# One-hot rows of the high digit: three of four made by VectorE, the fourth by GpSimd

## The chip, the cores and the metric

The kernel runs on one core of one Trainium2 chip. The metric is the device time of one execution in microseconds (us); the kernel before takes 5724.64 us, the median of three runs (5719.52 to 5729.92). The engines are TensorE (PE in the rows, its weight loads PEld), VectorE (DVE), ScalarE (ACT), GpSimd (POOL) and SyncE (SP), which here only issues DMAs.

## The reference, cut to what matters

The inputs are a table of 50,000 nodes with 128 features and 25,000 edges (src, dst). A layer norm with ReLU comes first, then two convolutions over at most four neighbours of each node, and then a second layer norm and a gated recurrent unit of five steps over the edges:

```python
h = jnp.maximum(_layernorm(x, axis=-1), 0.0)
x = x + _L0_gnn_ref(h, edge_index, ...)      # two layers: gather, sort of 4, einsum, batch norm
h = jnp.maximum(_layernorm(x, axis=-1), 0.0)
x = x + _L1_gnn_ref(h, edge_index, ...)      # 5 steps: h[col] @ W_msg.T, segment_sum, GRU
```

The first stage of the kernel does the first layer norm. Beside it, it finds for every edge how many earlier edges have the same source (its occurrence number) and how many edges each source has in all. Later stages turn these counts into ranks by which the messages of an edge are found.

## The kernel before, in words

The first stage is one block in which every engine has its own program; the engines meet only through semaphores. It goes over 49 chunks. A chunk `i` holds 1024 rows of `x` (8 for each of 128 partitions) and 512 edges, which are 4 columns `q` of 128 edges, so that edge column `j` is `4*i + q`. The source of an edge is split into a low digit (0 to 127) and a high digit (0 to 391).

For each chunk:

- VectorE writes the one-hot rows of the low digit for all four columns at once (`hot_lo`, L292), three chunks ahead of their use.
- GpSimd writes the one-hot rows of the high digit, one instruction of 128x392 for each column (`hot_hi`, L282). The rows stand in a ring of four chunks (`HR = 4`). GpSimd starts a chunk when VectorE has done the four reductions of the chunk that had the same place in the ring (`s_red`).
- TensorE transposes `hot_lo` (L441, a chunk's `turned`) and multiplies it with itself to find the pairs of equal low digits (L449, `pairs`). Then for each column: `psC`, the running count of all (low, high) pairs, grows by hot_lo x hot_hi (L475); `psL[q]` looks the count before this column up (L479) and adds the earlier edges of the same column (L482).
- ScalarE copies the transposed rows out of PSUM (`hotT`, L493), takes the square roots for the layer norm (L505, `roots`), copies the running count out after each column (`cnt_lo`, L499, `count`), and writes two normalised rows of `x` between these copies (`hb`, L514).
- VectorE picks the count of each edge from `psL[q]` by a product with its `hot_hi` row and a sum (L309, `reduce`, with a small second instruction that reads the accumulator), keeps the later pairs only (`same`, L301, `mask`), takes the layer norm's statistics (L319, `row_stats`) and moments (L326, `moments`), and makes its scale and shift (L332, L334, `columns`).

Each engine works in the order in which its code is written, and a wait holds up all that is behind it. ScalarE's order in a chunk is `kept(i + 1)`, `roots(i - 1)`, and then the four `count`s, so that the first count of a chunk stands behind the roots, and these wait for VectorE's moments of the chunk before. TensorE's `psC` of a column waits for the count of the column before (`s_run`) and for its own `hot_hi` row (`s_hot`).

Two pieces of VectorE's work come once: in chunk 0 the rows of an empty node (L339, L344, L348), and behind chunk 3 the index arithmetic for all edges (`edge_indices`, L355 to L378).

Of the kernel before, what the change touches and what calls it, by code (L numbers as in the profile page):

```python
# [8 lines left out]
ALU = mybir.AluOpType  # L9
# [12 lines left out]
NCH = NPAD // (P * RT)  # L22
LASTP = (N - (NCH - 1) * P * RT) // RT
EQ = EC // NCH
# [10 lines left out]
HR = 4  # L35
# [41 lines left out]
def build(nc, x, src, dst, conv, gru, out):  # L77
# [4 lines left out]
    def sb(name, shape, dt=F32, c=early):  # L82
        return c.enter_context(nc.sbuf_tensor(name, shape, dt))
# [4 lines left out]
    def sem(name):  # L88
        return ctx.enter_context(nc.semaphore(name))
# [26 lines left out]
    with ctx:  # L116
# [5 lines left out]
        iota_w = sb("iota_w", [P, HI], F32, ctx)  # L122
# [35 lines left out]
        s_hout = [sem("s1_h0"), sem("s1_h1")]  # L158
        s_low = sem("s1_low")
        s_hot = sem("s1_hot")  # L160
        s_hotT = sem("s1_hotT")
        s_hotc = sem("s1_hotc")
        s_same = sem("s1_same")
# [4 lines left out]
        s_red = sem("s1_red")  # L168
# [15 lines left out]
        with c1:  # L184
# [17 lines left out]
            hif = sb("hif", [P, EC], F32, c1)  # L202
# [3 lines left out]
            hot_hi = sb("hot_hi", [P, HR, EQ, HI], BF16, c1)  # L206
# [62 lines left out]
            @block.gpsimd  # L269
            def _(pool):  # L270
                nc.gpsimd.memset(edge_src[:], NPAD).then_inc(s_ms, 1)
                nc.gpsimd.iota(iw_i[:], [[1, HI]], base=0, channel_multiplier=0).then_inc(s_io, 1)
                nc.gpsimd.iota(ip_i[:], [[1, 1]], base=0, channel_multiplier=1).then_inc(s_io, 1)
                nc.gpsimd.memset(edge_dst[:], -1).then_inc(s_ms, 1)
                nc.gpsimd.memset(xb[XR][:], 0.0).then_inc(s_ms, 1)
                pool.wait_ge(s_dig, 1)
                for i in range(NCH):
                    if i >= HR:
                        pool.wait_ge(s_red, EQ * (i - HR + 1))
                    for q in range(EQ):  # L280
                        j = EQ * i + q
                        nc.gpsimd.tensor_scalar(hot_hi[:, i % HR, q, :], iota_w[:], hif[:, j:j + 1], None,  # L282
                                                ALU.is_equal).then_inc(s_hot, 1)

            @block.vector
            def _(dve):
                st = Steps(dve, s_dv)

                def ones_of_low(i):
                    if i >= HR:  # L290
                        dve.wait_ge(s_cnt, EQ * (i - HR + 1))
                    nc.vector.tensor_tensor(hot_lo[:, i % HR], iota_w[:, 0:P].unsqueeze(1).to_broadcast([P, EQ, P]),  # L292
                                            lof[:, EQ * i:EQ * (i + 1)].unsqueeze(2).to_broadcast([P, EQ, P]),
                                            ALU.is_equal).then_inc(s_low, 1)

                def mask(i):

                    dve.wait_ge(s_same, i + 1)
                    if i >= 2:
                        dve.wait_ge(s_look, EQ * (i - 1))  # L300
                    nc.vector.tensor_tensor(same[:, i % 2], psE[:], later[:].unsqueeze(1).to_broadcast([P, EQ, P]),  # L301
                                            ALU.mult).then_inc(s_mask, 1)

                def reduce(j):
                    i, q = j // EQ, j % EQ
                    dve.wait_ge(s_look, j + 1)
                    if j >= 2:
                        dve.wait_ge(s_red, j - 1)
                    nc.vector.tensor_tensor_reduce(  # L309
                        out=junk[:, j % 2], in0=psL[q][:], in1=hot_hi[:, i % HR, q, :], scale=1.0, scalar=0.0,  # L310
                        op0=ALU.mult, op1=ALU.add, accum_out=occ[:, j:j + 1]).then_inc(s_red, 1)

                def row_stats(i, t0, t1):
                    if t0 == 0:
                        dve.wait_ge(s_xin[x_buf(i)], 16 * (i // XR + 1 if i < NCH - 1 else 1))
                        if i:
                            dve.wait_ge(s_mv, RT * i)
                    for t in range(t0, t1):
                        nc.vector.bn_stats(stats[:, t, :], xb[x_buf(i)][:, t, :]).then_inc(s_st, 1)  # L319
# [82 lines left out]
                dve.sem_inc(s_dig, 1)  # L402
                for i in range(3):
                    ones_of_low(i)
                mask(0)
                for i in range(NCH):
                    for q in range(EQ):
                        if i == 0 and q == 2:
                            dve.wait_ge(s_par, 16 * 10)
                            for n in range(2):  # L410
                                nc.vector.tensor_scalar(blw[n][:], ones[:], blc[n][:, 0:1], None, ALU.mult
                                                        ).then_inc(s_blw, 1)
                        if i == 0 and q == 3:
                            dve.wait_ge(s_pbl, 2)
                            for n in range(2):
                                nc.vector.tensor_tensor(blank_p[n][:], psL[3][:, P * n:P * (n + 1)], bb[n][:], ALU.add
                                                        ).then_inc(s_bp, 1)
                            dve.wait_ge(s_bp, 2)
                            blank_rows()
                        reduce(EQ * i + q)  # L420
                        if q == 0 and i + 3 < NCH:
                            ones_of_low(i + 3)
                        if q == 1 and i:
                            columns(i - 1)
                        if q == 2 and i + 1 < NCH:
                            mask(i + 1)
                        row_stats(i, 2 * q, 2 * q + 2)
                    moments(i)
                    if i == 3:
                        edge_indices()  # L430
# [3 lines left out]
            @block.tensor  # L434
            def _(pe):
                def turned(i):
                    pe.wait_ge(s_low, i + 1)
                    if i >= 2:
                        pe.wait_ge(s_hotc, i - 1)
                    for q in range(EQ):  # L440
                        ins = nc.tensor.transpose(psT[i % 2][:, q, :], hot_lo[:, i % HR, q, :], identb[:])  # L441
                    ins.then_inc(s_hotT, 1)

                def pairs(i):
                    pe.wait_ge(s_hotc, i + 1)
                    if i:
                        pe.wait_ge(s_mask, i)
                    for q in range(EQ):
                        ins = nc.tensor.matmul(psE[:, q, :], hotT[:, i % 2, q, :], hotT[:, i % 2, q, :],  # L449
                                               start=True, stop=True)  # L450
                    ins.then_inc(s_same, 1)

                pe.wait_ge(s_dv, 10)
                turned(0)
                turned(1)
                pairs(0)
                for i in range(NCH):
                    if i + 2 < NCH:
                        turned(i + 2)
                    for q in range(EQ):  # L460
                        j = EQ * i + q
                        if q == 2 and i + 1 < NCH:
                            pairs(i + 1)
                        if i == 0 and q == 2:
                            pe.wait_ge(s_blw, 2)
                            for n in range(2):
                                nc.tensor.matmul(psL[3][:, P * n:P * (n + 1)], blw[n][:], wt[n][:], start=True, stop=True
                                                 ).then_inc(s_pbl, 1)
                        if i == 0 and q == 3:
                            pe.wait_ge(s_bp, 2)  # L470

                        pe.wait_ge(s_hot, j + 1)
                        if j:
                            pe.wait_ge(s_run, j)
                        nc.tensor.matmul(psC[:], hot_lo[:, i % HR, q, :], hot_hi[:, i % HR, q, :], start=j == 0, stop=True,  # L475
                                         skip_group_check=True).then_inc(s_cnt, 1)
                        if j >= EQ:
                            pe.wait_ge(s_red, j - EQ + 1)
                        nc.tensor.matmul(psL[q][:], hotT[:, i % 2, q, :], cnt_lo[:, j % EQ, :], start=True, stop=False)  # L479
                        if q == 0:  # L480
                            pe.wait_ge(s_mask, i + 1)
                        nc.tensor.matmul(psL[q][:], same[:, i % 2, q, :], hot_hi[:, i % HR, q, :], start=False, stop=True  # L482
                                         ).then_inc(s_look, 1)
# [1638 lines left out]
```

## Time and profile before

| | |
|---|---|
| median of three runs | 5724.64 us |
| the profiled execution, its span | 5725.79 us, 5724.0 us |
| busy share of the span: PE, DVE, ACT, POOL | 68%, 68%, 44%, 59% |
| first stage: `hot_hi` on GpSimd (L282) | 196 instructions, 269.6 us busy, 76.5 us idle before them |
| first stage: `reduce` on VectorE (L309) | 196 instructions, 108.5 us busy, 64.5 us idle before them |

How to read it: the span is the profiled execution from its first to its last instruction. Busy shares are means over several stages with different limits, so that the change, which touches the first stage alone, has to be read from that stage's stretch (the first 372 us or so). "Idle before" is the time that an engine sat still just before an instruction, and the releaser is what ended it. Instructions overlap a little at their ends: the spacing of two starts tells what an instruction costs its engine, and its duration is somewhat longer.

### The profile page before, as it was taken

To read this page: it belongs to the slowest core of one execution; us is meant where nothing else is said; L and a number is where in the kernel's file an instruction comes from. 1 tells how busy PE (TensorE), PEld (TensorE's weight loads), DVE (VectorE), ACT (ScalarE), POOL (GpSimd) and SP (SyncE) were. 2 spreads that over 40 slices of the span, in tenths; PEclk is the share of its full clock that TensorE was granted. 3 is DMA by queue.
4 is the path that set the end of the run, shared out by engine and by line. 5 is a ranking of instruction groups with operands and counts; after the bars stand their busy time and mean duration, and the time that the engine had idled before them with its cause. 6 is when DMAs were issued, how large, how long until landed. Compare 5 with 4: busy or idle time off the path is not lost. (4 is left out here: it accounts for less than half of the span.)

```text
span 5724.0 us, 58947 instructions
## 1 busy us (share of the span) xinstructions
PE 3866.7 (68%) x14140; PEld 2141.0 (37%) x14140; DVE 3902.2 (68%) x7616; ACT 2498.0 (44%) x4738; POOL 3394.9 (59%) x3399
## 2 busy tenths in 40 slices
PE   6754447500544750004888999999999998996597
PEld 4432223200222320003665555655565545553343
DVE  7876663587666368875777776876687678763276
ACT  6862222211222221103667744764585467544433
POOL 7857777774777727776647500740272047667766
PEclk9987668755766875557999999999999999997899
DMA  5642226775111687764877744764576357775555
GB/s 181 232 168 98 97 97 229 269 250 199 46 46 46 205 263 212 208 181 135 260 247 236 228 161 142 241 221 146 166 244 205 133 190 248 251 219 167 157 190 165
DMA packets 623120, 1056.09 MB, mean 185 GB/s; under 512 B 103800, under 2 KB 256270, under 8 KB 622780
## 3 DMA queue, kind: packets, MB, share of 16 engines
q1 hardware_dynamic: 508124, 837.53, 44.7%
q0 software_dynamic: 100544, 163.41, 10.3%
q10 hardware_dynamic: 14112, 51.39, 2.3%
q8 instruction: 119, 1.95, 0.1%
q14 instruction: 221, 1.81, 0.1%
HBM read 589.57 MB, written 467.96 MB: 185 GB/s over the span
## 5 line engine op out<-in xcount | busy, mean ns | idle before, releaser
L1753 POOL DMA_INDIRECT r_G<-msg_tab,srow x980 | 924.8, 944 | 1190.4 <-issue 1178.8
L826 PE MATMUL l_ps<-cv_V,cv_cwi 128*128 128x448 f32 x896 | 476.1, 699 | 846.0 <-DVEq L813 846.0
L826 PEld LDWEIGHTS l_ps<-cv_V,cv_cwi 128*128 128x128 f32 x896 | 219.2, 252 | 1102.9 <-issue 581.5
L1133 POOL DMA_INDIRECT x_tab<-a_r,node_pos x392 | 379.6, 968 | 226.2 <-issue 114.6
L1969 DVE TENSOR_TENSOR agg<-r_psS,agg 128x128 f32 x980 | 280.7, 286 | 290.1 <-PE r_psS L1846 217.3
L695 POOL DMA_INDIRECT o_tab<-cv_ob,put_idx x392 | 387.8, 989 | 148.5 <-issue 114.2
L1820 PE MATMUL r_psR<-r_hin,whh 128*128 128x512 f32 x882 | 455.3, 598 | 0.9 <-ACT r_ohn L1903 0.9
L687 POOL DMA_INDIRECT cv_M<-h_tab,gat_src x392 | 374.1, 954 | 119.4 <-issue 119.4
L1785 PEld LDWEIGHTS r_psM<-wmsg,r_hnew 128*128 128x128 f32 x2744 | 362.3, 193 | 170.5 <-issue 132.5
L1846 PE MATMUL r_psS<-r_sel,r_G 128*128 128x128 f32 x1960 | 296.0, 298 | 166.3 <-DMA r_G<-msg_tab,srow 165.9
L1480 PE MATMUL i_psNext<-i_rank,row 128*128 128x196 f32 x2 | 1.0, 612 | 565.6 <-DVEq L1402 565.6
L1785 PE MATMUL r_psM<-wmsg,r_hnew 128*128 128x128 f32 x2744 | 364.7, 276 | 3.9 <-DVE r_hnew L2031 3.9
L1846 PEld LDWEIGHTS r_psS<-r_sel,r_G 128*128 128x128 f32 x1960 | 258.9, 206 | 240.8 <-DMA r_G<-msg_tab,srow 239.5
L1796 PE MATMUL r_psHN<-r_hin,whh 128*128 128x512 f32 x656 | 341.0, 602 | 8.3 <-DMA r_hin<-ht_tab 8.3
L1820 PE MATMUL r_psZ<-r_hin,whh 128*128 128x512 f32 x642 | 328.9, 594 | 2.2 <-DVE r_d L2023 2.2
L1985 DVE TENSOR_TENSOR r_m<-r_psM,bmsg 128x512 f32<-128x512 f32 x343 | 237.0, 691 | 123.4 <-PE r_psM L1785 110.9
L282 POOL TENSOR_SCALAR hot_hi<-iota_w,hif 128x392 bf16<-128x392 f32 x196 | 269.6, 1391 | 76.5 <-DVE occ L309 70.0
L1910 ACT ACTIVATE r_dist<-iota_w,lrank 128x128 f32<-128x128 f32 x980 | 310.1, 391 | 0.0
L873 DVE SCALAR_TENSOR_TENSOR st_o<-st_h,ab,st_o 128x1024 f32<-128x1024 f32 x98 | 125.9, 1286 | 252.3 <-DMA st_o<-o_tab 252.3
L1941 ACT ACTIVATE r_r<-r_psR,brz 128x512 f32<-128x512 f32 x245 | 168.3, 687 | 295.3 <-PE r_psR L1826 295.3
L784 DVE COPY_PREDICATED l_ps<-l_ps,cv_M 128x896 f32<-128x896 int32 x56 | 61.6, 1099 | 329.6 <-DMA cv_M<-h_tab,gat_src 327.2
L2010 DVE TENSOR_TENSOR r_t<-r_t,r_psI 128x512 f32<-128x512 f32 x196 | 134.6, 687 | 196.5 <-PE r_psI L1890 196.5
(271 smaller groups left out, 10087.4 us busy)
## 6 DMA issues: line engine op xcount, KB each, us to landing
r_hin<-ht_tab SPq DMA_DIRECT2D x441, 256.0 KB
msg_tab<-r_m SPq DMA_DIRECT2D x392, 256.0 KB
ht_tab<-r_hnew SPq DMA_DIRECT2D x343, 256.0 KB
o_tab<-o_blank SPq DMA_DIRECT2D x98, 512.0 KB, 5.2
st_h<-h_tab SPq DMA_DIRECT2D x98, 512.0 KB, 3.7
st_o<-o_tab SPq DMA_DIRECT2D x98, 512.0 KB, 4.8
r_oin<-ht_tab SPq DMA_DIRECT2D x113, 256.0 KB, 3.5
hn_tab<-r_ohn SPq DMA_DIRECT2D x113, 256.0 KB, 3.4
```

The lines of the kernel that those rows point to most:

```text
L282: nc.gpsimd.tensor_scalar(hot_hi[:, i % HR, q, :], iota_w[:], hif[:, j:j + 1], None, ALU.is_equal).then_inc(s_hot, 1)
L687: pool.indirect_dma_start(M[i % CR][:, 1 + q, :], None, h_tab[layer], bass.IndirectOffsetOnAxis(ap=gat_src[:, j:j + 1], axis=0)).then_inc( ...
L695: pool.indirect_dma_start(o_tab[layer], bass.IndirectOffsetOnAxis(ap=put_idx[:, j:j + 1], axis=0), ob[i % 2][:, q, :], None, bounds_check= ...
L826: ins = nc.tensor.matmul(psO[:, h, 0:HW], cwi[m][:], V[i % 2][m][:, HW * h:HW * (h + 1)], start=m == 0, stop=m == 3)
L1133: pool.indirect_dma_start(x2_tab, bass.IndirectOffsetOnAxis(ap=node_pos[:, j:j + 1], axis=0), rb[i % RR][:, t, :], None).then_inc(s_out[i ...
L1753: pool.indirect_dma_start(G[g % GR][:, q, :], None, msg_tab[s % 3], bass.IndirectOffsetOnAxis(ap=srow[:, j:j + 1], axis=0)).then_inc(s_g[g ...
L1785: ins = nc.tensor.matmul(psM[:, t, :], hnew[k % 2][:, P * t:P * (t + 1)], wmsg[:], start=True, stop=True)
L1796: nc.tensor.matmul(psHN[k % 2][:], whh[:, 2 * D:3 * D], hin[k % 3][:], start=True, stop=True).then_inc(s_hn, 1)
L1820: ins = nc.tensor.matmul(ps, whh[:, g * D:(g + 1) * D], hin[k % 3][:], start=True, stop=not edges)
L1846: nc.tensor.matmul(psS[g % 2][:, q, :], G[g % GR][:, q, :], sel[g % 2][:, q, :], start=True, stop=True).then_inc(s_sel, 1)
L1910: nc.scalar.activation(dist[:, q, :], iota_w[:, 0:SW], ACT.Abs, bias=lrank[:, TQ * i + q:TQ * i + q + 1]).then_inc(s_di, 1)
L1969: nc.vector.tensor_tensor(agg[:, bass.ds(at[q], SW)], psS[g % 2][:, q, :], agg[:, bass.ds(at[q], SW)], ALU.add).then_inc(s_ev, 1)
```

## The change

GpSimd makes only the fourth row (`q = 3`) of each chunk, and signals it by a semaphore of its own. VectorE makes the other three: those of chunks 0 to 2 before its loop, behind the low digit's rows of the same chunk, and those of chunk `i + 3` inside chunk `i`, one behind each of the reductions `q = 1`, `2` and `3`. TensorE waits for the semaphore of whichever engine made the row. The rows themselves, their ring and their use stay as they were.

```diff
@@ gpsimd
                 for i in range(NCH):
                     if i >= HR:
                         pool.wait_ge(s_red, EQ * (i - HR + 1))
-                    for q in range(EQ):
-                        j = EQ * i + q
-                        nc.gpsimd.tensor_scalar(hot_hi[:, i % HR, q, :], iota_w[:], hif[:, j:j + 1], None,
-                                                ALU.is_equal).then_inc(s_hot, 1)
+                    j = EQ * i + EQ - 1
+                    nc.gpsimd.tensor_scalar(hot_hi[:, i % HR, EQ - 1, :], iota_w[:], hif[:, j:j + 1], None,
+                                            ALU.is_equal).then_inc(s_hotp, 1)
@@ vector
+                def ones_of_high(i, q):
+                    if i >= HR:
+                        dve.wait_ge(s_red, EQ * (i - HR + 1))
+                    j = EQ * i + q
+                    nc.vector.tensor_scalar(hot_hi[:, i % HR, q, :], iota_w[:], hif[:, j:j + 1], None, ALU.is_equal
+                                            ).then_inc(s_hot, 1)
...
                 for i in range(3):
                     ones_of_low(i)
+                    for q in range(EQ - 1):
+                        ones_of_high(i, q)
                 mask(0)
...
                         reduce(EQ * i + q)
                         if q == 0 and i + 3 < NCH:
                             ones_of_low(i + 3)
+                        if q and i + 3 < NCH:
+                            ones_of_high(i + 3, q - 1)
                         if q == 1 and i:
                             columns(i - 1)
                         if q == 2 and i + 1 < NCH:
@@ tensor
-                        pe.wait_ge(s_hot, j + 1)
+                        if q < EQ - 1:
+                            pe.wait_ge(s_hot, (EQ - 1) * i + q + 1)
+                        else:
+                            pe.wait_ge(s_hotp, i + 1)
```

VectorE in one chunk of the loop before, from the reduction of column 2 (`junk,occ`) to the moments (`BN_AGGR`):

```order
L309 ISA junk,occ<-psL,hot_hi 128x392
L309 ISA occ 128x1
L301 TENSOR_TENSOR same<-psE,later 128x512
L319 BN_STATS stats<-xb 128x6 x2
L309 ISA junk,occ<-psL,hot_hi 128x392
L309 ISA occ 128x1
L319 BN_STATS stats<-xb 128x6 x2
L326 BN_AGGR mv<-stats 128x2 x8
```

The same stretch of VectorE's program now (the lines have moved down by seven: the reduction is L316, the mask L308, the moments L333):

```order
L316 ISA junk,occ<-psL,hot_hi 128x392
L316 ISA occ 128x1
L300 TENSOR_SCALAR hot_hi<-iota_w,hif 128x392
L308 TENSOR_TENSOR same<-psE,later 128x512
L326 BN_STATS stats<-xb 128x6 x2
L316 ISA junk,occ<-psL,hot_hi 128x392
L316 ISA occ 128x1
L300 TENSOR_SCALAR hot_hi<-iota_w,hif 128x392
L326 BN_STATS stats<-xb 128x6 x2
L333 BN_AGGR mv<-stats 128x2 x8
```

Two of the chunk's three new rows (L300) stand between the reduction of column 2 and the moments; the third stands behind the reduction of column 1, which lies ahead of this stretch.

VectorE just before its loop now, where before the three `hot_lo` instructions stood one behind the other:

```order
L406 CAST hif<-hi_i 128x196
L407 CAST lof<-lo_i 128x196
L292 TENSOR_TENSOR hot_lo<-iota_w,lof 128x512
L300 TENSOR_SCALAR hot_hi<-iota_w,hif 128x392 x3
L292 TENSOR_TENSOR hot_lo<-iota_w,lof 128x512
L300 TENSOR_SCALAR hot_hi<-iota_w,hif 128x392 x3
L292 TENSOR_TENSOR hot_lo<-iota_w,lof 128x512
L300 TENSOR_SCALAR hot_hi<-iota_w,hif 128x392 x3
L308 TENSOR_TENSOR same<-psE,later 128x512
```

Nine rows now stand ahead of the first mask (L308), six of them ahead of the third `hot_lo`.

## Rows read from the trace of the kernel before

**Rows 1.** Waits, first 375 us: engine, line, releaser: total us, times, longest us

```profile
PEld psC L475 <- POOL hot_hi L282: 118.9, 87, 6.0
PE psC L475 <- ACT cnt_lo L499: 84.4, 48, 5.4
POOL hot_hi L282 <- DVE occ L309: 70.0, 43, 8.2
DVE junk L309 <- PE psL L482: 64.1, 95, 2.3
```

**Rows 2.** Windows: length, busy us (x instructions) by engine, granted clock, DMA share

```profile
core 0: us, PE busy (x) PEld busy (x) DVE busy (x) ACT busy (x) POOL busy (x), PEclk, DMA share, GB/s
100.00:340.00 240.00, 181.64 (x973) 112.13 (x972) 197.88 (x975) 194.50 (x486) 190.89 (x139) 1.00 0.66 228
170.45:177.36 6.91, 5.24 (x29) 3.23 (x28) 5.69 (x29) 5.60 (x15) 5.51 (x4) 1.00 0.66 228
351.03:357.95 6.92, 5.18 (x24) 2.94 (x24) 5.10 (x29) 5.60 (x14) 0.00 (x0) 1.00 0.81 322
64.72:74.40 9.68, 8.03 (x28) 5.05 (x28) 5.80 (x31) 5.73 (x14) 5.52 (x5) 0.65 0.07 8
```

**Rows 3.** Timeline, GpSimd: start us, us, instructions [idle before <- releaser]

```profile
170.45 5.51 POOL L282 TENSOR_SCALAR hot_hi<-iota_w,hif 128x392 bf16<-128x392 f32 x4 [1.40 <-DVE occ L309]
```

**Rows 4.** Timeline of one chunk, TensorE and ScalarE (same columns)

```profile
172.16 0.33 PE L475 MATMUL psC<-hot_hi,hot_lo 128*128 128x392 bf16 x1 [1.67 <-ACT cnt_lo L499]
...
174.86 0.33 PE L482 MATMUL psL<-hot_hi,same 128*128 128x392 bf16 x1
...
178.24 0.30 ACT L505 ACTIVATE root<-mv,epsc 128x8 f32<-128x8 f32 x1 [0.34 <-DVE mv L326]
178.45 0.48 ACT L499 ACTIVATE cnt_lo<-psC 128x392 f32<-128x392 f32 x1
...
179.07 0.33 PE L475 MATMUL psC<-hot_hi,hot_lo 128*128 128x392 bf16 x1 [1.67 <-ACT cnt_lo L499]
```

**Rows 5.** Timeline of the same chunk, VectorE

```profile
173.34 0.56 DVE L309 CUSTOM_DVE_ANT_0 junk<-psL,hot_hi 128x392 f32<-128x392 f32 x1 [0.59 <-PE psL L482]
...
175.22 0.57 DVE L309 CUSTOM_DVE_ANT_0 junk<-psL,hot_hi 128x392 f32<-128x392 f32 x1 [0.59 <-PE psL L482]
175.72 0.68 DVE L301 TENSOR_TENSOR same<-psE,later 128x512 bf16<-128x512 f32 x1
...
177.58 0.62 DVE L326 BATCH_NORM_AGGREGATE mv<-stats 128x2 f32<-128x6 f32 x8
178.12 0.53 DVE L309 CUSTOM_DVE_ANT_0 junk<-psL,hot_hi 128x392 f32<-128x392 f32 x1
```

**Rows 6.** Timeline, VectorE: like instructions without a row of GpSimd beside them

```profile
3.95 0.28 DVE L391 TENSOR_SCALAR ident<-iota_w,iota_p 128x128 f32<-128x128 f32 x1
4.15 0.28 DVE L392 TENSOR_SCALAR row<-ones,iota_p 128x128 f32<-128x128 f32 x1
...
8.17 0.26 DVE L396 TENSOR_SCALAR lo_i<-edge_src 128x196 int32<-128x196 int32 x1 [3.54 <-DMA edge_src<-in_src_dram]
8.35 0.25 DVE L397 TENSOR_SCALAR hi_i<-edge_src 128x196 int32<-128x196 int32 x1
...
395.63 0.35 DVE L590 CAST node_look<-rank 128x392 int32<-128x392 f32 x1
395.89 0.35 DVE L591 CAST node_pos<-rank 128x392 int32<-128x392 f32 x1
```

**Rows 7.** Timeline, VectorE: one form with GpSimd busy, then idle

```profile
54.12 0.54 DVE L368 TENSOR_SCALAR src_at<-tmpf 128x196 int32<-128x196 f32 x1
...
56.79 0.26 DVE L368 TENSOR_SCALAR dst_at<-tmpf 128x196 int32<-128x196 f32 x1
```

**Rows 8.** Timeline, VectorE: the first mask

```profile
13.43 0.69 DVE L301 TENSOR_TENSOR same<-psE,later 128x512 bf16<-128x512 f32 x1 [2.01 <-PE psE L449]
```

More of the change, by code:

```diff
@@ L160, in build @@
         s_hot = sem("s1_hot")
+        s_hotp = sem("s1_hot_pool")
         s_hotT = sem("s1_hotT")
```

## The prediction, made before the changed kernel ran

> **What bounds the kernel now.** I read the waits of the first stage first, then the busy time of each engine in single chunks, and then the timeline of one chunk engine by engine. The list of waits points at GpSimd: TensorE's weight loads of `psC` waited 118.9 us for `hot_hi`, 87 times [rows 1]. But the matmul of the same instruction waited 84.4 us for ScalarE's `cnt_lo`, and GpSimd itself waited 70.0 us for VectorE's `occ`. An engine that sits still because its ring is full cannot be the late one. One chunk of GpSimd shows it: four rows in 5.51 us behind an idle 1.40 us, together 6.91 us [rows 3]; and these rows are for a chunk four places on. So the weight load's wait is put down to the wrong one of two semaphores: what ended it was the count.
>
> The windows settle it. The chunk from 170.45 is 6.91 us long with GpSimd busy for 5.51; the one from 351.03, when GpSimd has made its last row, is 6.92 long with GpSimd at 0.00 [rows 2]. GpSimd sets nothing, and VectorE's instructions gain nothing from its silence either. The same two windows say that VectorE's sum is not the bound: 5.10 us against 5.69 (the last chunks have no `hot_lo`), and the same length.
>
> What does set the 6.91 us is a loop through three engines, read from one chunk:
> - TensorE: `psC` of column 1 starts at 172.16 after a wait for `cnt_lo`; `psL` of column 2 starts at 174.86 and takes 0.33, so it ends at 175.19 [rows 4]. With the handover to VectorE that is 175.22 - 172.16 = 3.06 us.
> - VectorE: the reduction of column 2 starts at 175.22 after a wait for `psL`; mask, statistics, the reduction of column 3, statistics and moments follow without a gap; the next reduction starts at 178.12 [rows 5]: 2.90 us.
> - ScalarE: the roots wait for these moments (178.24), the first count of the next chunk stands behind them (178.45, 0.48), and it releases `psC` of column 1 at 179.07 [rows 4]: 0.95 us.
>
> 3.06 + 2.90 + 0.95 = 6.91. VectorE's idle time in a chunk, 2 x 0.59 us, lies ahead of the reductions of columns 1 and 2 [rows 5], that is outside the stretch that is on the loop.
>
> **The change part by part.** *Removed from GpSimd*: three of four rows, some 4.1 of 5.51 us in a chunk [rows 3]. It is off the loop, so the gain is nothing; its one row still starts when its ring place is free, three chunks ahead of its use. TensorE's new waits (two semaphores in place of one) stay satisfied for the same reason, as VectorE's rows are made three chunks ahead, about 20 us. The wait inside `ones_of_high` is for VectorE's own reductions of the chunk before, long done; nothing queues behind it.
>
> *Added to VectorE*: three rows of 128x392 in each chunk. What one costs its engine (start to start) has no row in this trace, so it is put together: 196 columns without a pointer scalar take 8.35 - 8.17 = 0.18 us, 392 columns 395.89 - 395.63 = 0.26 [rows 6]. That is 0.08 us for 196 columns more, so 128 columns would be at 0.15; those with a pointer scalar (as the new rows have) stand at 4.15 - 3.95 = 0.20, so the scalar adds 0.05. One row: 0.26 + 0.05 = 0.31 us. Below, it is bounded by the 0.26 of the 392 columns without the scalar. Above, by 0.50, what the reduction of the same width takes from 175.22 to the next start at 175.72 [rows 5], which is the price if the new form (fp32 in, bf16 out) runs at one column a cycle. I take 0.31, as the nearest rows are of the same operation.
>
> Where they stand decides what they cost. The row behind the reduction of column 1 lies ahead of the wait for column 2: 0.31 fits into its 0.59 us [rows 5] and costs nothing (it would cost if it took over 0.59). The rows behind the reductions of columns 2 and 3 lie inside the 2.90 us and delay the moments, the roots, the count and `psC`: 2 x 0.31 = 0.62 us a chunk. The loop becomes 6.91 + 0.62 = 7.53 us. VectorE's sum, 5.69 + 3 x 0.31 = 6.62, stays below it.
>
> Rows are made inside chunks 0 to 45. Chunks 1 to 45 run this loop: 45 x 0.62 = 27.9 us.
>
> The rest is small and has both signs. Ahead of the loop nine rows cost 2.8 us without company, and up to 5.3 beside GpSimd's rows: an operation that took 0.26 us alone took 0.54 beside them [rows 7], 0.28 more. VectorE waited 2.01 us there [rows 8], so 0.8 to 3.3 us are left. In chunk 0 the three rows, and in chunk 4, which VectorE fills with index arithmetic, the row of column 1 too, have no cover: 4 x 0.31 = 1.2. Against that, GpSimd is then mostly idle, and some 19 once-only operations (12 for the empty node, 7 of the index arithmetic) can each win back up to 0.28: 0 to 5.3. Together -3.3 to +4.5; I take +1.
>
> Sum: 5725.79 (the profiled execution; its span is 5724.0) + 27.9 + 1 = 5754.7. The profile lies 1.15 above the median of 5724.64, so against the median 5753.5, rounded to 5754: 0.5% slower.
>
> **A rule weighed against the trace.** With 0.54 against 0.26 us the trace shows that VectorE and GpSimd get in each other's way, and by how much: 0.28 us, though GpSimd's rows run without a break there and one takes 1.38 (5.51 / 4) [rows 3, 7]. The Trainium skill's page "SBUF — State Buffer" (Who interferes with whom) has a stricter rule: a VectorE instruction in a two-port mode and a GpSimd instruction share one port pair, whoever starts first holds it to its end, and the other blocks fully. By the row, a meeting costs the loop 0.28 us; by the rule, up to a whole row of GpSimd. Only one meeting is at hand: the reduction of column 3 that frees GpSimd's ring place also precedes VectorE's third row.
>
> **The rivals.**
> - *The rows cost more.* At 0.50 us each: 45 x 1.00 = 45 us, 5771 with the +1. Or the third row meets GpSimd's each time: 45 x (0.62 + 0.28) = 40.5, 5766. For it: no row shows fp32 to bf16 at this width. Against it: the 0.26 us for 392 columns.
> - *The third row waits out GpSimd's*: 45 x (0.62 + 1.38) = 90 us, 5816. For it: both start on the same reduction. Against it: 0.28 us is the most seen, and VectorE needs no semaphore to go on.
> - *TensorE's clock falls.* Its busy share in a chunk goes from 5.24 / 6.91 = 76% to 5.24 / 7.53 = 70%, and the idle 1.67 us to 2.29. A chunk with a mean clock of 0.65 took 9.68 us, 2.77 more [rows 2]. One chunk in four: 11 x 2.77 = 30 us on top, 5784. Against it: from 100 to 340 us the clock is 1.00 with a gap in each chunk, and the longest wait of `psC` for a count in the stage was 5.4 us [rows 1, 2].
> - *No change.* Three rows are 0.93 us and VectorE idles 1.18 in a chunk: by the sums they fit, at 5725 to 5726. Against it: two of the three don't stand ahead of a wait. It needs the chain through the moments to have slack, and rows 4 and 5 show none.
> - *Faster*: the weight load's wait for `hot_hi` is real, and GpSimd's rows land after the count. It decides from the point where a row lands later than the 0.48 us count before it. Then the loop would fall to VectorE's sum, 6.62 us: 45 x 0.29 = 13 us less, 5712. Against it: GpSimd's own idle 1.40 us and the chunk without GpSimd that is just as long [rows 2, 3].
>
> **How the numbers follow.** Two rows on the loop at about 0.31 us: 66%, with its own range 45 x 0.52 - 3.3 = +20 to 45 x 0.70 + 4.5 = +36 us (0.35 a row is as far as I stretch the sum that made the 0.31). Dearer rows 18%, the clock 5%, the third row waiting out GpSimd's 3%, no change 4%, faster 4%. The range takes in the forecast and most of the dearer rows: 5744 to 5771. By the rivals, 92% for slower by over 0.2% (11 us, about what a measurement of this kernel can tell from no change), 4% for within it, 4% for faster.
>
> **What would show it.** Right: chunks of about 7.5 us between 100 and 340 us, with all 49 still behind each other; VectorE's rows some 0.31 us apart from what follows; VectorE's wait ahead of the reduction of column 1 still there, the one ahead of column 2 shorter by a row; `psC` of column 1 waiting about 2.3 us for `cnt_lo`; GpSimd almost idle; the later stages as long as before. Wrong: chunks at 6.9 us (the rows hide), below it (GpSimd was the bound), or 7.9 and more (dearer rows or a meeting with GpSimd: their spacing and what stands in GpSimd's timeline beside them tells which); a granted clock below 1.00 from 100 to 340 us.

## The result, and the profile after

The changed kernel takes 5791.11 us (median of six runs, 5783.18 to 5793.58) against 5730.28 us for the kernel before, timed beside it (six runs): a ratio of 1.0107, with a 95% interval of 1.0094 to 1.012. It is 61 us slower. The forecast was slower by 29 (27.9 for the rows, 1 for the rest), with a range that ended at 5771.

All of it comes from the first stage. The last moments of that stage start at 370.19 us before and at 430.62 us after, 60.4 us later. The rest of the profiled execution (5780.39 us) is 6 us shorter than before, which is no more than runs of one kernel differ by. The stage has become two kinds of chunk. Windows of the changed kernel, in the columns of [rows 2]: the stretch from 100 to 340 us, one short chunk, and the long one behind it:

```profile
core 0: us, PE busy (x) PEld busy (x) DVE busy (x) ACT busy (x) POOL busy (x), PEclk, DMA share, GB/s
100.00:340.00 240.00, 172.35 (x813) 108.73 (x812) 193.56 (x897) 163.82 (x407) 39.67 (x29) 0.91 0.54 191
203.96:211.55 7.59, 5.25 (x28) 3.23 (x28) 6.70 (x34) 5.60 (x14) 1.37 (x2) 1.00 0.61 207
211.55:220.79 9.24, 6.90 (x28) 4.47 (x28) 6.69 (x33) 5.72 (x14) 1.37 (x2) 0.82 0.50 174
```

Read beside [rows 2], where every such chunk took 6.91 us at a clock of 1.00. GpSimd is down to 1.37 us a chunk, as meant. The short chunk is 0.67 us longer than before at a full clock. The long one is 9.24 us. Its counts of instructions and the busy time of VectorE, ScalarE and GpSimd are nearly those of the short one, and about the same DMA traffic is spread over the longer time (174 GB/s in place of 207). What differs is TensorE: busy for 6.90 us in place of 5.25, at a granted clock of 0.82 in the mean. From 213.50 to 216.84 it is 0.50, the lower of the two levels (1.2 GHz in place of 2.4). Of the 45 chunks with new rows on the loop 24 take 7.57 to 7.59 us and 18 take 9.11 to 9.25, 9.22 in the mean (start to start of the moments); three are special (chunk 1, and chunks 4 and 5 at the index arithmetic).

VectorE in the short chunk; this answers to [rows 5]:

```profile
206.10 0.57 DVE L316 CUSTOM_DVE_ANT_0 junk<-psL,hot_hi 128x392 f32<-128x392 f32 x1 [0.59 <-PE psL L496]
...
206.59 0.42 DVE L300 TENSOR_SCALAR hot_hi<-iota_w,hif 128x392 bf16<-128x392 f32 x1
206.93 0.19 DVE L339 RECIPROCAL ln_cols<-root 128x8 f32<-128x8 f32 x1
...
207.98 0.57 DVE L316 CUSTOM_DVE_ANT_0 junk<-psL,hot_hi 128x392 f32<-128x392 f32 x1 [0.27 <-PE psL L496]
...
208.47 0.42 DVE L300 TENSOR_SCALAR hot_hi<-iota_w,hif 128x392 bf16<-128x392 f32 x1
208.81 0.68 DVE L308 TENSOR_TENSOR same<-psE,later 128x512 bf16<-128x512 f32 x1
...
210.27 0.42 DVE L300 TENSOR_SCALAR hot_hi<-iota_w,hif 128x392 bf16<-128x392 f32 x1
210.61 0.48 DVE L326 BATCH_NORM_STATS2 stats<-xb 128x6 f32<-128x128 f32 x2
211.01 0.62 DVE L333 BATCH_NORM_AGGREGATE mv<-stats 128x2 f32<-128x6 f32 x8
211.55 0.53 DVE L316 CUSTOM_DVE_ANT_0 junk<-psL,hot_hi 128x392 f32<-128x392 f32 x1
```

A row costs VectorE 208.81 - 208.47 = 0.34 us (0.335 over several). The one at 206.59 has eaten into the wait ahead of the reduction of column 2: 0.27 in place of 0.59. The other two stand in the stretch from that reduction to the end of the moments: 211.55 - 207.98 = 3.57 us in place of 2.90.

TensorE and ScalarE at the same place, which answers to [rows 4], with the reduction of column 2 in the long chunk as the last line:

```profile
204.91 0.33 PE L489 MATMUL psC<-hot_hi,hot_lo 128*128 128x392 bf16 x1 [2.35 <-ACT cnt_lo L513]
...
205.90 1.05 PE L460 MATMUL psE<-hotT 128*128 128x128 f32 x8
...
206.95 0.82 PE L493 MATMUL psL<-cnt_lo,hotT 128*128 128x392 f32 x2
...
211.66 0.30 ACT L519 ACTIVATE root<-mv,epsc 128x8 f32<-128x8 f32 x1 [1.01 <-DVE mv L333]
...
212.49 0.33 PE L489 MATMUL psC<-hot_hi,hot_lo 128*128 128x392 bf16 x1 [2.33 <-ACT cnt_lo L513]
...
213.50 1.92 PE L460 MATMUL psE<-hotT 128*128 128x128 f32 x8
215.21 0.53 PE L489 MATMUL psC<-hot_hi,hot_lo 128*128 128x392 bf16 x1
215.53 1.48 PE L493 MATMUL psL<-cnt_lo,hotT 128*128 128x392 f32 x2
...
217.22 0.57 DVE L316 CUSTOM_DVE_ANT_0 junk<-psL,hot_hi 128x392 f32<-128x392 f32 x1 [1.86 <-PE psL L496]
```

The roots wait longer for the moments, and TensorE's wait for the count is 2.35 us in place of 1.67. In the long chunk TensorE's instructions behind that wait are drawn out: the eight of `psE` take 1.92 us against 1.05, `psL` 1.48 against 0.82. They lie on the loop: from `psC` of column 1 to the reduction of column 2 it is 217.22 - 212.49 = 4.73 us here and 207.98 - 204.91 = 3.07 us in the short chunk, so that the long one pays 1.66 us for them. From the list of waits of the first 430 us, beside [rows 1]:

```profile
POOL hot_hi L282 <- DVE occ L316: 324.1, 45, 12.4
...
PE psC L489 <- ACT cnt_lo L513: 113.2, 48, 4.9
```

GpSimd now waits 324.1 us in place of 70.0, and TensorE waits for the count 113.2 us in place of 84.4.

The sum of the stage: 42 x (7.58 - 6.91) = 28.1 us for the rows in the regular chunks, 18 x (9.22 - 7.58) = 29.5 us for the clock, 1.0 in the three special chunks together and 2.0 at the start, which make 60.6 against the 60.4 measured. At 0.67 in all 45 chunks the rows alone would be 30.2.

### The profile page after: what moved, and what is told of

Same layout as the page of the kernel before. It is cut to its first block and busy times, and to the rows that moved or that the text cites. A ratio compares the mean times of both kernels' runs of the same rounds, so it can differ in the third digit from the quotient of the medians.

```text
span 5778.3 us, 58947 instructions
## 1 busy us (share of the span) xinstructions
PE 3900.6 (68%) x14140; PEld 2165.6 (37%) x14140; DVE 3950.2 (68%) x7763; ACT 2500.8 (43%) x4738; POOL 3184.4 (55%) x3252
## 5 line engine op out<-in xcount | busy, mean ns | idle before, releaser
L1840 PE MATMUL r_psR<-agg,wih 128*128 128x512 f32 x490 | 254.9, 602 | 9.8 <-DVE agg L1983 9.8
```

The lines of the kernel that those rows point to most:

```text
L1840: nc.tensor.matmul(ps, wih[:, g * D:(g + 1) * D], agg[:, CW * i:CW * (i + 1)], start=False, stop=True).then_inc((s_pr, s_pz)[g], 1)
```

## Experiments

The theory that the runs had to test: two rows on the loop lengthen each chunk by 0.67 us, and by making TensorE wait 2.3 us in each of them they bring its clock down in some, which costs as much again. The rival: the long chunks have another cause (a meeting of VectorE's rows with GpSimd's row, DMA, or what GpSimd no longer does), and the clock is only a sign of it.

**TensorE kept at work in its wait.**

```diff
+                        if q == 1 and i:
+                            pe.wait_ge(s_red, EQ * (i - 1) + 2)
+                            for _ in range(2):
+                                nc.tensor.matmul(psL[1][:, 0:256].rearrange("p (a b) -> p a b", a=2), hotT[:, i % 2, 0, :],
+                                                 hotT[:, i % 2, 0:2, :], start=True, stop=True)
```

What was expected: 

> The changed kernel, and in each chunk from 1 on two more fp32 matmuls of 256 columns on TensorE (about 0.9 us), written into the bank that column 1 overwrites next, in the gap in which TensorE waits for the count. Theory (TensorE's clock falls because the two rows on the loop leave it idle for 2.3 us in a chunk): the gap falls to about 1.4 us, the granted clock between 100 and 340 us is 1.00, every chunk takes 7.58 us, and the time is some 30 us below the changed kernel's 5791, about 5761. Rival (the chunks of 9.24 us have another cause, such as a meeting with GpSimd's row or with DMA, and the clock only goes along with it): chunks of 7.58 and 9.24 us alternate as before, about 5790 or more.

Measured: 5755.55 us, a ratio to the kernel before of 1.0054 (1.0035 to 1.0072), 36 us below the changed kernel (31 when each is taken against the kernel before timed beside it). Its window, and TensorE's timeline:

```profile
100.00:340.00 240.00, 194.40 (x1021) 126.37 (x1020) 212.04 (x979) 177.51 (x444) 42.79 (x32) 1.00 0.58 207
```

```profile
202.66 1.03 PE L485 MATMUL psL<-hotT 128*128 128x256 f32 x4
205.15 0.33 PE L494 MATMUL psC<-hot_hi,hot_lo 128*128 128x392 bf16 x1 [1.47 <-ACT cnt_lo L518]
```

The granted clock is 1.00, and apart from the start and the index arithmetic every chunk takes 7.57 to 7.59 us until the rows end; the long ones are gone. VectorE's rows, GpSimd's row and the DMAs are as in the changed kernel, so none of these made the chunks long. Work that computes nothing takes the loss from 1.07% to 0.54%. What is left is the loss by the rows, 0.67 us a chunk. Its stage ends at 397.78 us, 32.8 earlier than in the changed kernel: 29.5 of them are the 18 long chunks, and the rest is gained in chunks 1 and 5, where the changed kernel's clock was low too (0.69 and 0.64 in the mean).

**The same three rows at covered places.**

```diff
-                        if q and i + 3 < NCH:
-                            ones_of_high(i + 3, q - 1)
+                        if i + 3 < NCH:
+                            for r in [[0, 1], [2], [], []][q]:
+                                ones_of_high(i + 3, r)
```

What was expected: 

> The changed kernel with VectorE's three rows of a chunk at other places: two behind the reduction of column 0, one behind that of column 1, none behind columns 2 and 3. VectorE does the same work. Theory (the place decides: only what stands between the reduction of column 2 and the moments is on the loop): 2 x 0.335 = 0.67 us against 0.59 us of cover leaves 0.08 us a chunk, chunks of 7.0 us at a clock of 1.00, about 4 us above the kernel before, 5734. Rival (VectorE's sum, or its rows as such, make the chunk long): chunks of 7.5 us or more and about 5760 to 5790.

Measured: 5728.16 us, a ratio of 1.0001 (0.999 to 1.0011); every regular chunk 6.91 to 6.92 us. Its window, and VectorE's timeline (its columns 0 to 2):

```profile
100.00:340.00 240.00, 181.62 (x973) 112.15 (x972) 230.01 (x1079) 194.53 (x486) 44.12 (x35) 1.00 0.65 228
```

```profile
206.89 0.75 DVE L300 TENSOR_SCALAR hot_hi<-iota_w,hif 128x392 bf16<-128x392 f32 x2
207.56 0.48 DVE L326 BATCH_NORM_STATS2 stats<-xb 128x6 f32<-128x128 f32 x2
207.96 0.57 DVE L316 CUSTOM_DVE_ANT_0 junk<-psL,hot_hi 128x392 f32<-128x392 f32 x1
...
209.84 0.57 DVE L316 CUSTOM_DVE_ANT_0 junk<-psL,hot_hi 128x392 f32<-128x392 f32 x1 [0.26 <-PE psL L497]
```

VectorE makes the same 147 rows and the kernel is as fast as before: the place is all. The 0.08 us a chunk that I expected on top did not come. Two rows (206.89 to 207.56, 0.67 us) filled the first wait just so; the 0.59 of [rows 5] counts from the end of the instruction before, and its end overlaps the next start by some 0.08.

**One row on the loop in place of two.** The edit of the run before, with other places:

```diff
-                            for r in [[0, 1], [2], [], []][q]:
+                            for r in [[0], [1], [2], []][q]:
```

What was expected: 

> The changed kernel with its three VectorE rows of a chunk behind the reductions of columns 0, 1 and 2: the first two have cover, so that one row stands on the loop, not two. Theory: the clean chunk is 6.91 + 0.335 = 7.25 us and TensorE waits about 2.0 us for the count. Either the clock holds (1.00 between 100 and 340 us): 45 x 0.335 = 15 us above the kernel before, about 5742. Or it falls in some chunks here too: each such chunk adds about 1.65 us, and half as many of them as in the changed kernel make about 5757. Rival (the loss goes with the number of VectorE's rows, three as in the changed kernel): 5780 to 5790.

Measured: 5760.66 us, 1.0056 (1.0037 to 1.0075). Its window, and TensorE's wait:

```profile
100.00:340.00 240.00, 178.07 (x882) 111.04 (x883) 209.71 (x969) 176.81 (x440) 39.11 (x31) 0.94 0.59 209
```

```profile
208.22 0.33 PE L490 MATMUL psC<-hot_hi,hot_lo 128*128 128x392 bf16 x1 [2.01 <-ACT cnt_lo L514]
```

The clean chunk is 7.25 us, as worked out, and 9 chunks take 8.74 to 8.93: the clock falls here too, half as often. 45 x 0.335 = 15 us and 9 x 1.6 = 14 us on the 5725.22 beside it make 5754, 7 us below the median; the four runs went from 5750.19 to 5764.32. With the wait at 2.01 us the clock is 0.94 over the stretch, at 2.33 it is 0.91, at 1.67 (before) and 1.47 (filled) it is 1.00.

**The two rows without taking anything from GpSimd.** The kernel before, with two more rows on VectorE at the two places, into a tile that nothing reads:

```diff
+                        if q >= 2 and i + 3 < NCH:
+                            if i:
+                                dve.wait_ge(s_extra, 2 * i + q - 3)
+                            nc.vector.tensor_scalar(extra[:, q - 2], iota_w[:], hif[:, EQ * i + q:EQ * i + q + 1], None,
+                                                    ALU.is_equal).then_inc(s_extra, 1)
```

What was expected: 

> The kernel before, with GpSimd making all four rows as it did, and VectorE making two more such rows in each chunk 0 to 45 into a tile that nothing reads, at the two places on the loop (behind the reductions of columns 2 and 3). Theory: the loop is 7.58 us as in the changed kernel or, as GpSimd now runs beside the new rows, up to 2 x 0.28 us more, and TensorE's clock falls in some chunks as there: 5790 to 5830. Rival (what GpSimd no longer does is part of the loss, the two rows are not all of it): clearly less than the changed kernel, 5760 or below.

Measured: 5784.98 us, 1.0104 (1.0082 to 1.0127). Its window, and VectorE beside GpSimd's rows:

```profile
100.00:340.00 240.00, 172.74 (x816) 108.61 (x815) 200.11 (x873) 164.40 (x408) 148.01 (x117) 0.91 0.54 192
```

```profile
200.70 0.42 DVE L428 TENSOR_SCALAR extra<-iota_w,hif 128x392 bf16<-128x392 f32 x1
...
202.51 0.42 DVE L428 TENSOR_SCALAR extra<-iota_w,hif 128x392 bf16<-128x392 f32 x1
...
204.24 0.92 DVE L294 TENSOR_TENSOR hot_lo<-iota_w,lof 128x512 bf16<-128x512 f32 x1
202.68 5.08 POOL L284 TENSOR_SCALAR hot_hi<-iota_w,hif 128x392 bf16<-128x392 f32 x4 [2.50 <-DVE occ L311]
```

It is the changed kernel again: chunks of 7.58, 18 of about 9.2, the same clock. Taking three rows from GpSimd gave nothing, and the whole loss is made by two VectorE instructions a chunk. The new rows lost nothing to GpSimd's: the first runs in GpSimd's idle time, the second starts 0.17 us ahead of GpSimd's next row, and both take 0.42. What is longer is `hot_lo`, 0.92 us in this chunk (0.90 in the mean) in place of the 0.69 of the kernels before and after, and there it has cover.

**The loop cut, without and with the change.** ScalarE's roots moved behind the first count, in the kernel before and in the changed kernel:

```diff
-                    if 1 <= i <= NCH:
-                        roots(i - 1)
                     for q in range(EQ):
                         if i < NCH:
                             count(EQ * i + q)
+                        if q == 0 and 1 <= i <= NCH:
+                            roots(i - 1)
```

What was expected of the kernel before with it: 

> The kernel before, with ScalarE's roots of the chunk before moved from ahead of a chunk's first count to behind it. Theory (the loop of the kernel before runs from the reduction of column 2 through the moments and the roots to that count): the loop is cut, the chunk falls from 6.91 us towards the sums of the engines (5.7 us VectorE, 5.6 ScalarE, 5.5 GpSimd), say 5.9 to 6.2, and the time to about 5685 to 5700. Rival (the roots only happen to stand there, the chunk is bound by TensorE's own chain through the counts): no change, 5730.

Measured: 5693.01 us, 0.9943 (0.9925 to 0.996): faster than both kernels, and the fastest of all runs. Its window, ScalarE and TensorE:

```profile
100.00:340.00 240.00, 196.60 (x1038) 120.02 (x1036) 211.68 (x1059) 212.62 (x536) 191.24 (x139) 1.00 0.69 245
```

```profile
205.17 0.49 ACT L499 ACTIVATE cnt_lo<-psC 128x392 f32<-128x392 f32 x1
205.62 0.30 ACT L505 ACTIVATE root<-mv,epsc 128x8 f32<-128x8 f32 x1
205.81 0.33 PE L475 MATMUL psC<-hot_hi,hot_lo 128*128 128x392 bf16 x1 [1.03 <-ACT cnt_lo L499]
```

Chunks of 6.27 us in place of 6.91: the moments really were on the loop, by way of the order of two lines on ScalarE. I had hoped for 5.9 to 6.2.

What was expected of the changed kernel with it: 

> The changed kernel with ScalarE's roots behind the first count, as in the run that made the kernel before faster (chunks of 6.27 us, 5693). Theory: the moments are no longer on a loop with the count, so the rows cost only what VectorE lacks: its sum is 5.69 + 3 x 0.335 = 6.70 us, chunks of 6.7 to 6.95 us, 45 x (0.43 to 0.67) = 19 to 30 us above that run, 5712 to 5724, and the clock stays at 1.00 as TensorE waits less than the 1.67 us of the kernel before. Rival (the rows delay TensorE in the same way whatever the order on ScalarE, clock included): 60 us above that run, about 5753.

Measured: 5700.32 us, 0.9951 (0.9933 to 0.9969), chunks of 6.52 us (two of 6.6). Its window:

```profile
100.00:340.00 240.00, 201.56 (x1026) 118.84 (x1025) 236.77 (x1139) 202.51 (x516) 47.91 (x35) 1.00 0.69 241
```

The clock holds and the change costs 0.25 us a chunk: VectorE has hardly a wait left (three in these 240 us) and is the bound. It costs less than I expected (6.7 to 6.95). I had added the rows to VectorE's busy time, which counts in full the ends of the two instructions ahead of a wait, some 0.08 us each, that overlap the next one where no wait stands; the starts tell 6.91 - 2 x 0.67 = 5.57 us before, and with three rows of 0.335 that is 6.57, near the 6.52 measured. So the 60 us of the change are mostly a price of the place, on a loop that another order opens; there the same work costs 0.25 us a chunk, and at the covered places of the run further up it costs nothing.

## Why the prediction was wrong, step by step

- *What bounds the kernel.* GpSimd is not the bound, and TensorE's wait for `hot_hi` is not real: held, as the change took three quarters of GpSimd's rows and gave nothing. The loop through column 2's reduction, moments, roots and count: held, by the run that cut it.
- *The price of a row*: 0.31 us forecast, 0.335 measured: the new form runs near the rows that the sum was made from, not at the 0.50 of the reduction. Slightly low: 45 x 0.67 = 30.2 us in place of 27.9.
- *The place*: two on the loop, one covered. Held, by the 0.27 us wait and by the run with all three covered.
- *VectorE's sum* was given as 6.62 us a chunk, below the loop; 6.57 by the starts. It did not matter here.
- *The start*: nine rows ahead of the loop beside GpSimd's own. The start of the changed kernel:

```profile
14.27 1.57 DVE L300 TENSOR_SCALAR hot_hi<-iota_w,hif 128x392 bf16<-128x392 f32 x3
15.77 0.67 DVE L308 TENSOR_TENSOR same<-psE,later 128x512 bf16<-128x512 f32 x1
```

  Three rows take 15.77 - 14.27 = 1.50 us here, 0.50 each in the mean, and the first mask starts 2.3 us later than in [rows 8]; 0.8 to 3.3 were forecast. The whole of the small terms came out at about the +1 that was taken: 2.0 at the start, and chunks 1, 4 and 5 together 1.0 longer where 3 x 0.67 would be 2.0. As a low clock has part in chunks 1 and 5, that is no test of each term.
- *The third row beside GpSimd's*, which the port rule of the Trainium skill's page "SBUF — State Buffer" (Who interferes with whom) could have made dear: it starts first, at 210.27, and takes its 0.34 us, with GpSimd's row 0.18 us behind it. At the start of the kernel GpSimd's row stands first:

```profile
10.67 0.41 DVE L300 TENSOR_SCALAR hot_hi<-iota_w,hif 128x392 bf16<-128x392 f32 x1
9.40 2.04 POOL L282 TENSOR_SCALAR hot_hi<-iota_w,hif 128x392 bf16<-128x392 f32 x1 [6.72 <-DVEq L409]
210.45 1.37 POOL L282 TENSOR_SCALAR hot_hi<-iota_w,hif 128x392 bf16<-128x392 f32 x1 [6.22 <-DVE occ L316]
```

  In that rule of the Trainium skill who starts first holds the ports to the end of its instruction. The trace agrees for the row at 210.27. For the one at 10.67 it does not: that row starts and ends inside GpSimd's, which goes on to 11.44, and takes its usual time. The measurement decides: there is no full block of that row, and no row of VectorE took over 0.75 us in any run.
- *The step that failed: TensorE's clock was priced at nothing in the sum.* It stood among the rivals at 5%, with the right mechanism (the wait for the count grows to 2.29 us; 2.33 to 2.35 measured) but as a thing that would hardly happen. It happened in 18 of 45 chunks. My reason against it, a clock of 1.00 from 100 to 340 us with a gap in each chunk, was a reason about a gap of 1.67 us and said nothing of one of 2.3. The other reason, that the longest wait of `psC` for a count was 5.4 us, speaks for the rival: that wait lies at the start of the kernel before, outside the stretch from 100 to 340 us, and the clock is down in the chunk in which it ends:

```profile
29.46 0.48 PE L475 MATMUL psC<-hot_hi,hot_lo 128*128 128x392 bf16 x1 [5.43 <-ACT cnt_lo L499]
27.97:37.02 9.05, 7.37 (x28) 4.84 (x28) 5.79 (x29) 2.77 (x6) 9.05 (x8) 0.67 0.61 246
```

  The rival's own price came out by luck: 11 x 2.77 = 30 us stood there, and 18 x 1.64 = 29.5 us were measured, more chunks at less each, as the chunk that I priced it by was slowed over a longer part. These 29.5 us are missing from the sum, as much as the rows. The run with the clock held lost 30 us against the kernel before, where the sum without the clock had 29; part of that closeness is luck too, as the rows cost 2 us more than forecast and chunks 1 and 5 of that run were shorter than those of the kernel before.
- *The range* followed from that: its upper end came from dearer rows, which did not come, and it left the clock out.

## What to carry to other kernels

An instruction added to an engine costs its time where it stands between the wait that ended last and the next release, and nothing where a wait follows that it fits into: put new work ahead of the engine's own waits, and look for the order on another engine that makes the loop in the first place. Where a longer loop leaves TensorE idle for longer in each turn than any regular turn of the trace shows, the clock that the trace shows is no evidence for the longer one: price a fall with rows at the lower level and give it a real chance. A trace that names a producer as the releaser is checked against the producer's own wait; one that sits still for its ring isn't late.

## What the runs showed of the hardware

- The granted clock fell in a repeating way with TensorE idle for only 2.0 or 2.3 us at a time and busy for the rest of the chunk: 9 chunks at 2.01, 18 at 2.33, none at 1.67, 1.47 or 1.03. Whether the length of the wait decides or how busy TensorE is over the whole was not separated: the filled run changed both, and in these runs the longer wait always goes with the smaller busy share. Why some chunks and not others are hit stays open.
- A VectorE row of 128x392 (fp32 in, bf16 out, a pointer scalar) takes 0.335 us from start to start alone, and 0.33 to 0.67 beside GpSimd's rows at the start (0.51 in the mean of nine); GpSimd's own rows there took 2.04 to 2.11 us, against 1.37 later on. `hot_lo`, with two inputs in SBUF, took 0.69 us beside GpSimd's rows in the kernel before, and 0.90 in the mean where VectorE had two rows more in each chunk. That it is a matter of when it starts within GpSimd's row was not tested.
